# Experts stage: router weights held stationary in four column tiles, gate weights spread in halves, variance on GpSimd after the first eight units

### Which function is being tuned?

```python
def _L1_ffn_ref(x, router_w, router_b, expert_w, expert_b):
    ...
    router_probs = jax.nn.softmax(x @ router_w + router_b, axis=-1)
    top_p, top_i = jax.lax.top_k(router_probs, K)          # E = 8, K = 2
    top_p = top_p / jnp.sum(top_p, axis=-1, keepdims=True)
    expert_out = jnp.einsum('bnd,edc->bnec', x, expert_w) + expert_b
    gathered = jnp.take_along_axis(expert_out, top_i[..., None], axis=2)
    return jnp.einsum('bnk,bnkc->bnc', top_p, gathered)
...
t = _to_tokens(x)
t = t + _L1_ffn_ref(_ln_t(t), L1_ffn_router_w, L1_ffn_router_b, L1_ffn_expert_w, L1_ffn_expert_b)
```

### What was edited?

- The router's weights become the stationary operand, 128x32 (the 16 columns padded with 16 of zero), in four column tiles; the tokens are the moving operand. The four matmuls write 32 partitions of `rt` each, with experts on partitions. ScalarE copies this to a new tile `raw` (`take_raw`), TensorE transposes it once (`turn_logits`), and ScalarE takes the logits out of the transposed block with a strided read. The semaphore `raw_made` replaces `l_made` where the reuse of `xt` is guarded.
- `spread_out` is cut in two calls, one for each pair of banks, each of which waits only for VectorE's read of that pair. `flip` lies between the two calls of group 1, `rate` between the two of group 0.
- ScalarE takes the logits at the start of the next step, ahead of `take_turned`.
- The variance (`tensor_scalar` on 128x8) moves from VectorE to GpSimd for all units but the first eight.

```diff
--- before.py
+++ after.py
@@ -1394,7 +1394,7 @@
             cut[name] = pack[:, at:at + width]
             at += width
         select = m.sb("select", [P, H, EP, P], F16)
-        router = m.sb("router", [P, H * E])
+        router = m.sb("router", [P, 2 * H * E])
         expert = m.sb("expert", [P, EP, C])
         xs = [m.sb(f"x{q}", [P, H, R, C]) for q in range(8)]
         rest = [m.sb(f"rest{q}", [P, H, R, C]) for q in range(4)]
@@ -1411,6 +1411,7 @@
         lift = [m.sb(f"lift{q}", [P, T]) for q in range(4)]
         T4 = 4 * T
         logit = [m.sb(f"logit{q}", [P, 4, T * E]) for q in range(2)]
+        raw = m.sb("raw", [P, P])
         below = m.sb("below", [P, T4, E])
         first = m.sb("first", [P, T4, E])
         second = m.sb("second", [P, T4, E])
@@ -1438,6 +1439,7 @@
             m.sem(n) for n in ("counted", "var_made", "scaled", "multiplied", "known", "xn_made", "xt_made", "zt_made", "l_made", "l_copied"))
         ranked, weighed, share_made, w_made, w_turned, w_copied, w_split = (
             m.sem(n) for n in ("ranked", "weighed", "share_made", "w_made", "w_turned", "w_copied", "w_split"))
+        raw_made, raw_copied = m.sem("raw_made"), m.sem("raw_copied")
         spread_made = [m.sem(f"spread_made{q}") for q in range(2)]
         xe_made = m.sem("xe_made")
         xn_dve = m.sem("xn_dve")
@@ -1459,6 +1461,10 @@
         def row_block(u):
             return bass.ds(u.n * R, R)
 
+        def early(u):
+
+            return not u.looped and u.n < SHARED
+
         def rated(s):
 
             if s.looped or s.n > RAMP + 1:
@@ -1521,7 +1527,7 @@
                     for i in (2 * part, 2 * part + 1):
                         dve.bn_stats(stats[q][:, i * H:(i + 1) * H, :].rearrange("p t s -> p (t s)"),
                                      xs[u.mod(8)][:, :, i, :].rearrange("p h c -> p c h")).then_inc(counted, 1)
-                    if part == 1:
+                    if part == 1 and early(u):
                         dve.wait_ge(counted, (u.n + 1) * R)
                         dve.tensor_scalar(var[q][:], stats[q][:, :, 2], 1.0 / C, 1e-5, ALU.mult, ALU.add
                                           ).then_inc(var_made, 1)
@@ -1583,7 +1589,7 @@
                 def take_weights():
                     dve.wait_ge(folded, 1)
                     dve.tensor_copy(expert[:].rearrange("p e c -> p (e c)"), pb[0][:, 0:EP * C]).then_inc(weights_made, 1)
-                    dve.tensor_copy(router[:], pb[1][:, 0:H * E]).then_inc(weights_made, 1)
+                    dve.tensor_copy(router[:], pb[1][:, 0:2 * H * E]).then_inc(weights_made, 1)
 
                 def normalise(u):
                     if not u.real or u.looped or u.n >= SHARED:
@@ -1630,7 +1636,14 @@
                     if not u.real:
                         return
                     q = u.mod(4)
-                    pool.wait_ge(var_made, u.n + 1)
+                    if early(u):
+                        pool.wait_ge(var_made, u.n + 1)
+                    else:
+                        pool.wait_ge(counted, (u.n + 1) * R)
+                        pool.sem_inc(seen, 1)
+                        pool.tensor_scalar(var[q][:], stats[q][:, :, 2], 1.0 / C, 1e-5, ALU.mult, ALU.add
+                                           ).then_inc(var_made, 1)
+                        pool.wait_ge(var_made, u.n + 1)
                     if (u - 4).real:
                         pool.wait_ge(xn_made, u.n - 3)
                         if not u.looped and u.n - 4 < SHARED:
@@ -1730,9 +1743,18 @@
                         return
                     act.wait_ge(xt_made, u.n + 1)
                     if (u - 4).real:
-                        act.wait_ge(l_made, u.n - 3)
+                        act.wait_ge(raw_made, u.n - 3)
                         act.wait_ge(doubled[(u - 4).mod(8)], (u - 4).div(8) * (16 * H * 2) + 16 * H * 2)
                     act.activation(xt[u.mod(4)][:], tp[:], ACT.Copy).then_inc(zt_made, 1)
+
+                def take_raw(u):
+
+                    if not u.real:
+                        return
+                    act.wait_ge(raw_made, u.n + 1)
+                    if (u - 1).real:
+                        act.wait_ge(l_made, u.n)
+                    act.activation(raw[:], rt[:, 0:P], ACT.Copy).then_inc(raw_copied, 1)
 
                 def take_logits(u):
                     if not u.real:
@@ -1740,7 +1762,8 @@
                     act.wait_ge(l_made, u.n + 1)
                     if (u - 8).real:
                         act.wait_ge(w_made, u.div(4) - 1)
-                    act.activation(logit[(u.base // 4) % 2][:, u.mod(4), :], rt[:, 0:T * E], ACT.Copy
+                    act.activation(logit[(u.base // 4) % 2][:, u.mod(4), :].rearrange("p (i k) -> p i k", i=R),
+                                   rt[:, P:2 * P].rearrange("p (i k) -> p i k", i=R)[:, :, 0:H * E], ACT.Copy
                                    ).then_inc(l_copied, 1)
 
                 def weigh(u):
@@ -1786,6 +1809,11 @@
 
                 def step(s):
                     turn = s.mod(4)
+                    rated_before = rated(s - 1)
+                    take_logits(rated_before[0])
+                    for u in rated_before[1:]:
+                        take_raw(u)
+                        take_logits(u)
                     take_turned(s - 2)
                     if turn == 3:
                         take_shares(s + 1)
@@ -1795,9 +1823,8 @@
                         weigh(s + 2)
                     normalise(s + 9, 1)
                     take_outputs(s - 1)
+                    take_raw(rated(s)[0])
                     store(s - 3)
-                    for u in rated(s):
-                        take_logits(u)
 
                 act.activation(primed[:], numbers[:, 0:1], ACT.Sigmoid)
                 run(act, step)
@@ -1830,9 +1857,15 @@
                     if u.mod(4) == 3 and (u - 7).real:
                         pe.wait_ge(w_split, u.div(4, -7) + 1)
                     for i in range(R):
-                        ins = pe.matmul(rt[:, i * H * E:(i + 1) * H * E], xt[u.mod(4)][:, i * P:(i + 1) * P], router[:],
+                        ins = pe.matmul(rt[32 * i:32 * i + 32, 0:P], router[:], xt[u.mod(4)][:, i * P:(i + 1) * P],
                                         start=True, stop=True)
-                    ins.then_inc(l_made, 1)
+                    ins.then_inc(raw_made, 1)
+
+                def turn_logits(u):
+                    if not u.real:
+                        return
+                    pe.wait_ge(raw_copied, u.n + 1)
+                    pe.transpose(rt[:, P:2 * P], raw[:], ident[:]).then_inc(l_made, 1)
 
                 def turn_shares(u):
                     if not u.real:
@@ -1844,23 +1877,23 @@
                                            shares[:, k * R:(k + 1) * R].rearrange("p q l x -> p (q l x)"), ident[:])
                     ins.then_inc(w_turned, 1)
 
-                def spread_out(u, g):
-
-                    if not u.real:
-                        return
-                    if g == 0:
+                def spread_out(u, g, pair):
+
+                    if not u.real:
+                        return
+                    if g == 0 and pair == 0:
                         pe.wait_ge(w_split, u.div(4) + 1)
                         pe.sem_inc(seen, 1)
                     if g or (u - 1).real:
-                        pe.wait_ge(xe_made, u.n * PAIRS + g * 2)
+                        pe.wait_ge(xe_made, u.n * PAIRS + g * 2 + pair - 1)
                         pe.sem_inc(seen, 1)
                     rows = wt16[(u.base // 4) % 2][:, u.mod(4) * P:(u.mod(4) + 1) * P]
                     for e in range(EP):
-                        for k, (h, i) in enumerate(FOURS[g]):
+                        for k in (2 * pair, 2 * pair + 1):
+                            h, i = FOURS[g][k]
                             ins = pe.matmul(pb[k][:, e * P:(e + 1) * P], select[32 * i:32 * i + 32, h, e, :],
                                             rows[32 * i:32 * i + 32, :], start=True, stop=True)
-                            if e == EP - 1 and k % 2:
-                                ins.then_inc(spread_made[k // 2], 1)
+                    ins.then_inc(spread_made[pair], 1)
 
                 def add_experts(u, half):
                     if not u.real:
@@ -1892,29 +1925,35 @@
                     pe.wait_ge(loaded, 32)
                     pe.matmul(pb[0][:, 0:EP * C], cut["center"], cut["expert"], start=True, stop=False)
                     pe.matmul(pb[0][:, 0:EP * C], cut["deal"], cut["expert_bias"], start=False, stop=True)
-                    pe.matmul(pb[1][:, 0:H * E], cut["center"], cut["router"], start=True, stop=False)
-                    pe.matmul(pb[1][:, 0:H * E], cut["deal"], cut["router_bias"], start=False, stop=True
+                    pe.matmul(pb[1][:, 0:2 * H * E], cut["center"], cut["router"], start=True, stop=False)
```

(23 more changed lines are left out.)

### Where does the old version spend its time?

One profiled execution on the slowest core, in us unless ns is written; L12 is line 12 of the kernel. 1 busy time (PEld: TensorE's weight loads), 2 busy tenths in 40 slices (PEclk: granted clock), 3 DMA queues, 4 the chain that ended last, 5 costly groups with the idle time before them and its releaser, 6 DMA issues. The chain is left out here.

```text
span 1831.4 us, 38162 instructions
## 1 busy us (share of the span) xinstructions
PE 1597.8 (87%) x10716; PEld 1043.2 (57%) x10716; DVE 1402.7 (77%) x4523; ACT 1200.4 (66%) x2952; POOL 1009.2 (55%) x1722
## 2 busy tenths in 40 slices
PE   6999989897859979789999989996859999999997
PEld 3444458775745567655555577875744444444442
DVE  7999840455969978799999811567859999999985
ACT  6999956332749978568888844335756666666641
POOL 6888840244767700067777710456855666666642
PEclk9999999999989989889999999999958999999999
DMA  4787774688995373058987764888965666666642
GB/s 147 203 218 211 199 212 119 197 277 283 314 317 163 114 271 153 11 169 232 256 245 230 219 196 131 276 268 288 377 193 157 188 185 183 188 184 187 174 139 81
DMA packets 387912, 373.41 MB, mean 204 GB/s; under 512 B 155040, under 2 KB 303264, under 8 KB 385696
## 3 DMA queue, kind: packets, MB, share of 16 engines
q1 hardware_dynamic: 334368, 302.23, 55.7%
q10 hardware_dynamic: 53376, 69.22, 11.1%
HBM read 186.80 MB, written 150.99 MB: 184 GB/s over the span
## 5 line engine op out<-in xcount | busy, mean ns | idle before, releaser
L584 PE MATMUL cp_pv<-conv_weight,cp_zt 64*128 64x320 f32 x2048 | 364.1, 464 | 34.0 <-DVE cp_b_stage L366 24.5
L1578 DVE TENSOR_TENSOR ex_xe<-ex_spread,ex_xd 128x1024 f32<-128x1024 f32 x256 | 301.0, 1217 | 28.9 <-PE ex_spread L1860 28.9
L364 DVE SCALAR_TENSOR_TENSOR a_res<-cp_pv,cp_mask,cp_sig 128x64 f32<-128x64 f32 x1024 | 263.7, 321 | 46.7 <-ACT cp_sig L523 38.4
L523 ACT ACTIVATE cp_sig<-cp_pv 128x384 f32<-128x384 f32 x512 | 243.1, 490 | 70.6 <-PE cp_pv L584 65.2
L584 PEld LDWEIGHTS cp_pv<-conv_weight,cp_zt 64*128 64x128 f32 x2048 | 175.2, 186 | 166.1 <-issue 142.5
L1876 PE MATMUL ex_po<-ex_xe,ex_expert 128*64 128x512 f32 x1024 | 251.2, 612 | 0.0
L794 PE MATMUL cp_pv<-a_res,cc_room 128*128 128x256 f32 x896 | 209.2, 384 | 20.5 <-DMA cc_room<-b_scratch 17.5
L503 ACT ACTIVATE cp_xn<-cp_x,cp_lift,cp_rstd 128x64 f32<-128x64 f32 x512 | 195.7, 438 | 32.5 <-POOL cp_lift L449 32.5
L794 PEld LDWEIGHTS cp_pv<-a_res,cc_room 128*128 128x128 f32 x896 | 170.6, 196 | 45.4 <-DMA cc_room<-b_scratch 26.0
L906 POOL TENSOR_TENSOR cc_p<-cc_p,cc_room 128x512 f32<-128x512 f32 x64 | 104.1, 1626 | 146.7 <-DVE cc_room L875 144.9
L1723 ACT ACTIVATE ex_xn<-ex_x,ex_lift,ex_rstd 128x64 f32<-128x64 f32 x480 | 171.5, 429 | 8.6 <-POOL ex_lift L1643 8.6
(11 more groups left out here) (212 smaller groups left out, 3283.6 us busy)
## 6 DMA issues: line engine op xcount, KB each, us to landing
gate_scratch<-cp_sig SPq DMA_DIRECT2D x128, 256.0 KB, 2.8
cc_room<-b_scratch SPq DMA_DIRECT2D x128, 256.0 KB, 3.1
ex_xd<-ex_xt SPq DMA_DIRECT2D x256, 128.0 KB, 2.7
b_scratch<-cp_b_stage SPq DMA_DIRECT2D x120, 256.0 KB, 3.9
cp_x<-in_x SPq DMA_DIRECT2D x64, 256.0 KB, 3.4
cc_room<-gate_scratch ACTq DMA_DIRECT2D x64, 256.0 KB, 4.2
cc_p<-in_x SPq DMA_DIRECT2D x64, 256.0 KB, 4.5
after_conv<-cc_p ACTq DMA_DIRECT2D x64, 256.0 KB, 3.8
```

The source lines that it names most:

```text
L364: dve.scalar_tensor_tensor(a_res[:, h, :, row], bank[:, h, 3 * C:4 * C], mask_sb[:, h, row:row + 1], sig[u.mod(2)][:, 0, h, i, :], ALU.mul ...
L523: act.activation(sig[u.mod(2)][:, :, :, i, :].rearrange("p k h c -> p h k c"), pv[slot(u, i)][:, :, 0:3 * C].rearrange("p h (k c) -> p h k ...
L584: pe.matmul(pv[slot(u, i)][:, h, 0:COLS], zt[u.mod(2)][half, i * P:(i + 1) * P], weight[half, :], start=True, stop=True).then_inc(v_made, 1)
L1578: dve.tensor_tensor(xe[u.mod(2)][:, :, h, :].rearrange("p e (i t) -> p e i t", t=P)[:, :, i::2, :], spread[:, 2 * k:2 * k + 2, :].rearrang ...
```

### What were the times without the change?

| | |
|---|---|
| median of 3 runs | 1831.16 us (1826.32 to 1834.92) |
| profiled execution | 1833.2 us, its span 1831.4 us |
| whole span: TensorE, VectorE, ScalarE, GpSimd busy | 87%, 77%, 66%, 55% |
| stretch 1600 to 1640 us of the experts stage (40 us) | TensorE 38.34, VectorE 37.74, ScalarE 28.02, GpSimd 26.08 us busy; granted clock 1.00 |
| longest waits in 1560 to 1760 us that TensorE and VectorE had for each other | TensorE 8.3 us for `ex_xe`, VectorE 8.0 us for `ex_spread` |

### What was expected?

TensorE and VectorE were taken to bound each other in the experts stage. A unit falls from 7.02 to about 6.75 us, 0.27 us over 56 units, 15 us in all, giving 1816 us, range 1802 to 1830.

### Did it help?

Change in run time: +0.61%.

The changed kernel took 1839.76 us (median of 7, 1836.95 to 1846.70) against 1831.16 us for the kernel before (median of 7, 1825.31 to 1836.37): a ratio of 1.0061, 95% interval 1.0037 to 1.0085. It is slower, where 1816 us, within 1802 to 1830, was forecast.

A forecast was written before the change was run, and what follows sets the result against it.

The forecast's parts named there:

- The step that failed: Experts stage: TensorE's step falls from 6.57 to 6.2 to 6.4 us, a unit from 7.02 to about 6.75 us.
- GpSimd's variance fit in idle time: Experts stage: the variance moved to GpSimd, about 0.3 us, was said to fit in that engine's idle time.
- The step on the rating: TensorE's rating, 1.00 us: four column tiles take 0.25 to 0.6 us, one transpose adds 0.15 us.
- the copy of the outputs: ScalarE's copy, awaited by TensorE's outputs' transpose, was said to let at most about 0.4 us of the rating come back.
- The step on VectorE: VectorE, busy 37.74 of 40 us, loses variance and most of its wait for spread weights, at most 0.64 us a unit.
- its wait for the spread: VectorE's wait for the spread weights, 8.0 us over 28 units or 0.28 us a unit, was mostly to go.
- the floor of 6.6 us a unit: VectorE's remaining work in the experts stage, with the choosing, was said to stand as a floor of about 6.6 us.
- The rival named in the forecast: Logits' longer path delays GpSimd's choosing; VectorE waits over 1 us one turn in four: about 1842 us; slower had chance 0.11.

### Why was the prediction wrong?

The forecast was 1816 us, faster by 15; the kernel took 1839.8 us, slower by 0.61%. A unit is 1,024 tokens, a step is the time from one unit's output to the next, and four steps make a group, as the experts are chosen for four units at once. The stage is the experts stage alone, about 500 us. Steps and stages are from one profiled execution of each kernel.

**The step that failed.** The forecast counted what the spread in halves would save VectorE, but had no term for what it costs TensorE, and it had GpSimd's variance fit in idle time, so at no cost. So it had TensorE's step fall from 6.57 to 6.2 to 6.4 us, and it came out at 6.69; and it had a unit fall from 7.02 to 6.75 us, where four units went from 28.34 to 29.40 us, 7.09 to 7.35 us a unit.

**The main cause.** The spread in halves costs TensorE twice the time, and this eats what the new router frees. Sixteen f16 matmuls over all four row groups of 32 partitions held TensorE 0.33 us; eight over two row groups also held it 0.32 or 0.33 us, and there are now four such calls a step instead of two. In the changed kernel the rating fell by 0.65 us, the extra transpose cost 0.11 us, the extra spreads 0.66 us, and the step came out at 6.69 us. Added alone to the kernel before, the halves lengthened TensorE's step without a stall from 6.57 to 7.22 us and the time by 1.58%, of which five stalls of TensorE, told of at the end, are about 8 us of the 30.7 by which the stage grew. The starts of the single matmuls show why: before, four start together, in four rounds; in a half call two start together, in four rounds too, since a pair of banks holds only two of the four row groups. The Trainium skill, "TensorEngine Tiling (Array Packing)", section Key Properties, says that "Different tiles can execute LdWeights and Matmul in parallel"; the trace agrees, as 16 matmuls on four row tiles took no longer than 8 on two. The same section says that a change of the tiling mode drains the engine; of the 0.33 us of either kind of call, 0.14 us lie between its last start and the next group of matmuls, and no run here tells whether a drain is part of them.

**The second cause.** The variance on GpSimd makes the chain that ends in the shares longer: from the start of GpSimd's residual to that of the shares it took 4.70 us before and 5.11 to 5.19 us in the changed kernel; of the 0.4 to 0.5 us more, 0.20 us are the instruction and the rest the handovers around it. GpSimd was busy only 26 of 40 us. But an engine with idle time can still be the last to arrive: TensorE's weight loads already waited 0.20 us for the shares before, and its matmuls waited 0.77 us in the changed kernel. As the only change, this move cost 0.92% of the time (about 17 us), although it took VectorE's busy time down; 8.0 us of that show in the stage of its profile, and the rest was not located. Put back on VectorE in the changed kernel, it gave 2.9 us of the stage back; the ratios, 1.0061 and 1.0047, lie within each other's doubt.

**How they add up.** In the profiles four units took 28.34 us before. With only the router and ScalarE's new order they took 28.43, with the halves as well 29.12, with the variance on GpSimd as well 29.40: 0.09, 0.69 and 0.28 us. The times rise in the same order (ratios 1.0031, 1.0047 and 1.0061), but with about 0.2% of doubt each they can't give the size of one step, and the first is more than its profile shows: 2.7 to 8.4 us where the stage grew by 0.6. So a part of the loss with the router alone remains open.

**The step on the rating was right in sign, and its size came out small.** Forecast was that four column tiles take 0.25 to 0.6 us (0.35 measured), the transpose 0.15 (0.11), and a step of 6.2 to 6.4 us. With the router new and each spread in one call it was 6.43. What stopped it there was not the copy of the outputs, as forecast, but the ring of spread, VectorE's two multiplies (2.35 us) and spread: 2.94 us. Over four units nothing was left with the router alone: 28.43 against 28.34, since two steps of the four are set by the choosing chain, and the one with the shares grew from 7.22 to 7.49 us, as TensorE waited there for GpSimd's shares in four cases of seven and for the logits' copy in three.

**The step on VectorE failed.** Its variance went (37.74 to 34.82 us busy of 40), but its wait for the spread, said to vanish for the most part, rose from 8.0 to 11.8 us in 200. A share of 94% busy was read as a bound; VectorE was then one of two engines in a ring with TensorE, and its idle moments were already waits on others. Two of its figures were off as well. The variance was priced at its mean of 0.36 us, which holds 0.17 us of work and, once in four units, a delay of about 0.7 us beside GpSimd's shares. And the floor of 6.6 us a unit is 37.74 of 40 in 7.02 us, so the variance is still in it; without it VectorE was busy 6.38 us a unit.

**The rival named in the forecast** (logits through two copies, GpSimd and the choosing later, 1842 us) had nearly the right time, but by luck, as it has neither the halves nor the variance in it, and only a part of the mechanism: ScalarE's copy of the turned outputs started in most steps 0.92 us after their transposes instead of 0.69, and VectorE's wait for GpSimd in the choosing rose from 2.1 to 5.2 us in 200, at most 0.9 us at a time where over 1 us was said. But putting ScalarE's order back gained nothing: with the copy of the turned outputs ahead of the logits again the kernel took 1842.9 us, as TensorE then waited up to 1.1 us for the logits' copy. The wait sat ahead of the shares' transposes, where TensorE waited for both GpSimd's shares and the logits' copy. With the transposes moved behind the first half of the expert products, the stage lost 6.6 us; with each spread in one call as well, the kernel was level with before (ratio 0.9997, 0.9979 to 1.0015).

### What carries over to other kernels?

Before cutting a group of small matmuls in two, see which row or column tiles each part still fills: the part can cost as much as the whole. Moving a small instruction to an engine with idle time is free only if that engine is not the last to arrive anywhere; read its longest chain, not its busy share. Price it by the smallest and the median duration as well as by the mean: here the mean held a delay beside another engine's instruction. Where two chains end within half a microsecond at one wait, shortening one shows little: move the wait.

### What was not expected of the hardware?

In some kernels TensorE stood still for about 1.6 us in the middle of a step, in a given kernel always in the same step of a group, in no wait that the profile shows. Timeline of the kernel with only the variance moved, weight loads and matmuls:

```profile
1644.90 3.57 PE L1887 MATMUL ex_po<-ex_xe,ex_expert 128*64 128x512 f32 x8
...
1648.40 0.43 PEld L1829 LDWEIGHTS ex_tp<-ident,ex_xn 128*128 128x128 f32 x4 [1.61 <-issue]
```

The same group took 1.94 us elsewhere. The 44 steady units had five such steps with only the half spreads (about 8 us of the 30.7 us by which that stage grew), three with only the variance moved (about 2 us of 8.0), one (of about 2 us) in each of the kernels with the turned outputs first, and none in the kernel before or the changed one. What causes them was not found.
